# Graph attention and experts on one core: four buffers for broadcast rows, and comparisons placed between additions

## The diff under test

For the wide attends the broadcast rows of local destinations get four buffers (`RB`) instead of two, so that SyncE loads the row of group g + 4 once the comparison of group g is done, where it loaded that of g + 2. The comparison `places` is cut in two halves (`PARTS`). VectorE no longer makes the two comparisons of `hots` and that of `places` ahead of the eight additions: one half of `hots` stands ahead of each of the first two additions, and one half of `places` ahead of each of the next two. The narrow attend keeps two buffers, the whole comparison and its order.

```diff
--- before.py
+++ after.py
@@ -923,9 +923,11 @@
     mid = (G - helped) // 2
     narrow_ = F < D
     MB = 2 if narrow_ else 4
+    PARTS = 1 if narrow_ else 2
+    RB = 2 if narrow_ else 4
     sem = lambda n: c.sem(name + n)
     s_stage, s_M, s_MT, s_er, s_z, s_w = sem("stage"), sem("M"), sem("MT"), sem("er"), sem("z"), sem("w")
-    s_row, s_const = [sem("row0"), sem("row1")], sem("const")
+    s_row, s_const = [sem(f"row{b}") for b in range(RB)], sem("const")
     s_sc, s_main, s_add, s_init = sem("sc"), sem("main"), sem("add"), sem("init")
     s_gat = [c.dma_sem(f"{name}gat{r}") for r in range(R)]
     s_zd, s_sa = sem("zd"), sem("sa")
@@ -933,7 +935,7 @@
         sb = lambda n, sh, dt=F32: c.sb(name + n, sh, dt, ctx)
         idx = sb("idx", [P, R, G], I32)
         ring = sb("ring", [P, R, G, slot])
-        M, MT, row = sb("M", [P, MB, G, P]), sb("MT", [P, 2, G, P]), sb("row", [P, 2, G, P], BF16)
+        M, MT, row = sb("M", [P, MB, G, P]), sb("MT", [P, 2, G, P]), sb("row", [P, RB, G, P], BF16)
         z, wt = sb("z", [P, 2, G, heads]), sb("wt", [P, 2, G, 1])
         ps_const, ps_weights = c.ps(name + "pc", [P, 512], ctx), c.ps(name + "pw", [P, 512], ctx)
         numbers, own_number = ps_const[:, 0:P], ps_const[:, P:P + 1]
@@ -954,25 +956,25 @@
             @block.sync
             def _(sp):
                 def load_row(g, b):
-                    if not below(g, 2):
-                        sp.wait_ge(s_MT, g - 1)
+                    if not below(g, RB):
+                        sp.wait_ge(s_MT, (g - RB + 1) * PARTS)
                     sp.dma_start(row[:, b].rearrange("p k e -> p (k e)"),
                                  edges.locals[at(g * G, G), :].rearrange("k e -> (k e)").partition_broadcast(P)).then_inc(s_row[b], 16)
-                for g in range(2):
+                for g in range(RB):
                     load_row(g, g)
                 if side:
                     side.loads(sp)
 
                 def turn(i):
                     for r in range(R):
-                        load_row(i * R + r + 2, r % 2)
+                        load_row(i * R + r + RB, r % RB)
                         if side:
                             side.store(sp, i, r)
                 loop(sp, TURNS, turn, peel=side.PEEL if side else 0)
                 if side:
                     side.stored(sp)
-                for b in range(2):
-                    sp.wait_ge(s_row[b], (NG // 2 + 1) * 16)
+                for b in range(RB):
+                    sp.wait_ge(s_row[b], (NG // RB + 1) * 16)
 
             @block.gpsimd
             def _(pool):
@@ -1037,7 +1039,7 @@
                             pe.wait_ge(s_z, g)
                     elif not below(g, 2):
                         pe.wait_ge(s_z, g - 1)
-                    pe.wait_ge(s_MT, g + 1)
+                    pe.wait_ge(s_MT, (g + 1) * PARTS)
                     for k in range(G):
                         mm = pe.matmul(ps_e[b][:, k, :], MT[:, b, k, :],
                                        er[:, at(ids[k]), 0:2 * heads].rearrange("p a h -> p (a h)"), start=True, stop=True)
@@ -1079,8 +1081,8 @@
                 if not one:
                     st(v.memset(ring[:, :, :, F + heads:F + heads + 1], 1.0))
 
-                def hots(g, m):
-                    for half in range(2):
+                def hots(g, m, halves=range(2)):
+                    for half in halves:
                         cols = edges.dst_cols[:, at(g * G + 4 * half, 4)].unsqueeze(2).to_broadcast([P, 4, P])
                         v.tensor_tensor(M[:, m, 4 * half:4 * half + 4, :], numbers.unsqueeze(1).to_broadcast([P, 4, P]), cols,
                                         ALU.is_equal).then_inc(s_M, 1)
@@ -1102,15 +1104,18 @@
                     a = acc[:, at(tid), 0:nr].rearrange("p a f -> p (a f)")
                     v.tensor_tensor(a, a, ps_o[k][:, 0:nr], ALU.add).then_inc(s_add, 1)
 
-                def places(b, loaded):
-                    v.wait_ge(s_row[b], loaded * 16)
-                    v.tensor_tensor(MT[:, b].rearrange("p k e -> p (k e)"), row[:, b].rearrange("p k e -> p (k e)"),
-                                    own_number.to_broadcast([P, G * P]), ALU.is_equal).then_inc(s_MT, 1)
+                def places(b, rb, loaded, parts=range(PARTS)):
+                    v.wait_ge(s_row[rb], loaded * 16)
+                    for part in parts:
+                        n = G // PARTS
+                        ks = slice(n * part, n * part + n)
+                        v.tensor_tensor(MT[:, b, ks].rearrange("p k e -> p (k e)"), row[:, rb, ks].rearrange("p k e -> p (k e)"),
+                                        own_number.to_broadcast([P, n * P]), ALU.is_equal).then_inc(s_MT, 1)
                 v.wait_ge(s_const, 2)
                 for g in range(2):
                     if g < MB // 2:
                         hots(g, g)
-                    places(g, 1)
+                    places(g, g, 1)
 
                 def turn(i):
                     for r in range(R):
@@ -1125,10 +1130,14 @@
                         st(v.scalar_tensor_tensor(zb, zb, 0.2, zb, ALU.mult, ALU.max))
                         st.wait()
                         v.tensor_tensor(zb, zb, ps_e[b][:, :, heads:2 * heads], ALU.subtract).then_inc(s_z, 1)
-                        if not narrow_:
-                            hots(g + 2, (r + 2) % MB)
-                        places(r % 2, i * (R // 2) + r // 2 + 2)
+                        rb, loaded = (r + 2) % RB, i * (R // RB) + (r + 2) // RB + 1
+                        if narrow_:
+                            places(r % 2, rb, loaded)
                         for k in range(G):
+                            if k < 2 and not narrow_:
+                                hots(g + 2, (r + 2) % MB, [k])
+                            elif k in (2, 3) and not narrow_:
+                                places(r % 2, rb, loaded, [k - 2])
                             if not (first(i) and r == 0):
                                 add(g - 1, k, ids[k])
                         if side:
```

## The program it belongs to

```python
def gat_layer(h, W, a_src, a_dst, src, dst, concat):
    hp = (h @ W.T).reshape(n, nh, nf)
    e = (hp[src] * a_src).sum(-1) + (hp[dst] * a_dst).sum(-1)
    e = jnp.where(e > 0, e, NEG_SLOPE * e)
    e_max = jax.ops.segment_max(e, dst, num_segments=n)
    ex = jnp.exp(e - e_max[dst])
    e_sum = jax.ops.segment_sum(ex, dst, num_segments=n)
    alpha = ex / (e_sum[dst] + 1e-16)
    out = jax.ops.segment_sum(hp[src] * alpha[..., None], dst, num_segments=n)
```

## Where the time went without the edit

| | us |
|---|---|
| median of 3 executions | 7609.42 |
| lowest, highest | 7582.68, 7612.81 |
| profiled execution, its time | 7594.15 |
| profiled execution, its span | 7592.1 |
| VectorE busy, whole span | 4562.4 (60%) |
| TensorE matmul busy | 5498.8 (72%) |
| GpSimd busy | 4317.8 (57%) |
| granted TensorE clock, mean | 0.782 of full |

### One profiled run, no edit

One profiled execution on the slowest core, in us unless ns is written; L12 is line 12 of the kernel. 1 busy time (PEld: TensorE's weight loads), 2 busy tenths in 40 slices (PEclk: granted clock), 3 DMA queues, 4 the chain that ended last, 5 costly groups with the idle time before them and its releaser, 6 DMA issues. The chain is left out here.

```text
span 7592.1 us, 112683 instructions
## 1 busy us (share of the span) xinstructions
PE 5498.8 (72%) x24830; PEld 4388.4 (58%) x24831; DVE 4562.4 (60%) x10376; ACT 2365.4 (31%) x7955; POOL 4317.8 (57%) x4558
## 2 busy tenths in 40 slices
PE   3677777577777734991788887677777379999993
PEld 2555555455555533661666665566666367777773
DVE  4667767745555573755577777466666545555547
ACT  3333333232222211331444444322222122323220
POOL 0666666166666612003477776377777067777772
PEclk9788777678787856995867777777777589999995
DMA  4444444354444412221454444344444032222257
GB/s 164 127 130 130 128 126 133 107 160 133 138 137 136 140 56 79 69 68 48 122 133 133 133 132 114 108 132 132 132 132 128 8 78 52 57 52 57 52 55 182
DMA packets 477042, 821.88 MB, mean 108 GB/s; under 512 B 101198, under 2 KB 290501, under 8 KB 475376
## 3 DMA queue, kind: packets, MB, share of 16 engines
q0 software_dynamic: 200032, 468.97, 25.9%
q1 hardware_dynamic: 262304, 336.91, 13.9%
q10 hardware_dynamic: 14592, 14.68, 0.6%
HBM read 711.47 MB, written 109.96 MB: 108 GB/s over the span
## 5 line engine op out<-in xcount | busy, mean ns | idle before, releaser
L984 POOL DMA_INDIRECT g_ring<-table,g_idx x3328 | 3149.2, 946 | 1268.9 <-issue 966.3
L1070 PE MATMUL g_po<-g_ring,g_M 128*128 128x257 f32 (+3 forms) x8832 | 2654.8, 458 | 1026.6 <-DVE acc L1103 438.4
L1070 PEld LDWEIGHTS g_po<-g_ring,g_M 128*128 128x128 f32 x8832 | 1898.6, 243 | 1628.7 <-DVE acc L1103 611.8
L1103 DVE TENSOR_TENSOR acc<-acc,g_po 128x257 f32 (+2 forms) x3328 | 1414.5, 425 | 710.7 <-DVE acc L1103 408.9
L984 POOL DMA_INDIRECT g_ring<-tab_s,g_idx x1088 | 1027.5, 944 | 351.9 <-issue 323.6
L1042 PEld LDWEIGHTS g_pe<-er,g_MT 128*128 128x128 f32 x6720 | 905.4, 211 | 135.4 <-issue 102.3
L1107 DVE TENSOR_TENSOR g_MT<-g_row,g_pc 128x1024 f32<-128x1024 bf16 x562 | 682.2, 1214 | 441.3 <-DMA g_row<-e1locals 438.0
L1042 PE MATMUL g_pe<-er,g_MT 128*128 x6720 | 870.1, 265 | 70.2 <-DVE g_MT L1107 46.2
L1020 ACT ACTIVATE g_ring<-g_ring 128x32 f32<-128x32 f32 (+1 forms) x3328 | 772.9, 321 | 6.8
L992 ACT COPY g_idx<-e1src_cols 128x8 int32 (+1 forms) x428 | 84.0, 197 | 1756.9 <-PE g_po L1070 1693.5
L1085 DVE TENSOR_TENSOR g_M<-g_pc,e1dst_cols 128x512 f32<-128x512 f32 x848 | 545.8, 685 | 5.3 <-ACT g_pc L996 5.3
(11 more groups left out here) (373 smaller groups left out, 4797.2 us busy)
## 6 DMA issues: line engine op xcount, KB each, us to landing
g_row<-e1locals SPq DMA_DIRECT2D x424, 256.0 KB, 4.1
g_ring<-table,g_idx POOLq DMA_INDIRECT x3328, 2.8
g_row<-e2locals SPq DMA_DIRECT2D x138, 256.0 KB
y_dram<-v_ys SPq DMA_DIRECT2D x64, 384.0 KB
g_ring<-tab_s,g_idx POOLq DMA_INDIRECT x1088, 2.4
m_y<-y_dram ACTq DMA_DIRECT2D x16, 896.0 KB, 11.3
s_hT<-turned_x SPq DMA_DIRECT2D x98, 128.0 KB, 2.9
m_y<-y_dram SPq DMA_DIRECT2D x12, 896.0 KB, 11.1
```

The lines of the kernel that those rows point to most:

```text
L984: pool.indirect_dma_start(out=ring[:, r, k, 0:width], out_offset=None, in_=table, in_offset=bass.IndirectOffsetOnAxis(ap=idx[:, r, k:k + 1 ...
L1070: pe.matmul(ps_o[k][:, 0:nr], M[:, r % MB, k, :], ring[:, r, k, 0:nr], start=True, stop=True).then_inc(s_main, 1)
L1103: v.tensor_tensor(a, a, ps_o[k][:, 0:nr], ALU.add).then_inc(s_add, 1)
```

## A guess before measuring

GpSimd's gather issue, 10.0 us a group, was taken as the bound in the wide attends. Of 226 us excess (131 + 95), 205 us were counted as gained: 7609 - 205 = 7404 us, range 7365 to 7480.

## On the chip

Run time went down by 3.3%.

The kernel after takes 7357.93 us (median of 4 executions, 7347.96 to 7362.66), the kernel before 7611.11 us in the same comparison (7582.68 to 7618.74): ratio 0.9672, 95% interval 0.9645 to 0.9699. By that ratio 250 us are gone (229 to 270); the two medians lie 253 us apart.

The account below looks back on a forecast made before the run.

Parts of the forecast that it names:

- the floor: Wide attends: GpSimd issues gathers without pause, 10.0 us a group, and sets the pace once the row wait is gone.
- The two stages without side work: Two wide attends with gathers at 1039.7 and 1039.6 us, forecast to stay as they were.
- the rows were late and not slow: Row loads behind SyncE's store come late; rival: transfers slow from competing gathers, nothing won, 7690 us, chance of slower 0.03.
- VectorE would fit under 10.0 us a group: Wide attends with side work: without row wait VectorE needs 9.7 us a group in the first, 8.3 in the second.
- the discount: Gain in the attends with side work counted as 205 us of 226, since the first attend's margin is thin.
- the 226 us: Attends with side work: gathers' excess over GpSimd's pace, 131 + 95 us, all that buffers and order can give.
- the comparisons moved between additions: VectorE in wide attends: they fill some latency gaps, give the first attend room, nothing that counts beside GpSimd.

## Review

### Why the prediction was right in its mechanism and too small in its size

The main cause: in the first two of four wide attention stages a dense product is computed beside the attention, and SyncE both stores its tiles and loads the broadcast rows that VectorE compares, one row for each group of eight gathers. SyncE stood in the wait ahead of that store while the buffer for the next row was already free, 14 us in the place looked at. The load went out too late, and VectorE stood still at every second group (435 us in the profile before). Its turn grew beyond the 10.0 us in which GpSimd issues the eight gathers of a group, and GpSimd had to stop: 1171 and 1134 us for the gathers of a stage that can be issued in 1039 us. After the change all four stages take 1039 us, and 250 us are gone. Four buffers with the old order of VectorE took 7368.8 us against 7622.1 us before; the kernel before with only that store and the fetches behind it moved one group later, two buffers and the old order kept, took 7369.4 us. Either cure alone gives it all.

- The prediction held GpSimd's issue of gathers to be the floor, below which nothing can be won here. That was right. After the change GpSimd waits for little but the 0.30 us between two gathers, and VectorE waits for the gathers, 216 us in 800 us of the second stage. The two stages without side work stayed at 1039 us, as forecast.
- That the rows were late and not slow was right: with the store moved, the wait for these rows fell from 438 us to 6.4 us, with the same two buffers and the same transfers.
- That VectorE would fit under 10.0 us a group once the wait was gone was right, and narrowly so in the first stage: the forecast was 9.7 us, and with four buffers and the old order it had 0.14 us of the 10.0 to spare. The new order widens that to 0.65 us (52.3 us in 800 us).
- The step that failed is the size of the gain, in two terms of the sum. The first is the discount, "205 us of the 226" for a thin margin. Nothing should have been taken off: the prediction itself had VectorE's turn under the floor in both stages, and both reached it (1038.8 and 1038.7 us). The second is the 226 us itself, put down as all that the change could give. It was one execution's figure, read from a profiled run of 7594 us, 17 us below the median of 7611 us; yet the sum subtracted it from a median, 7609 us. A second profile of the kernel before, at 7629 us, had 1193.0 and 1141.2 us in these stages, 252 us over the floor of 1041 us; 29 of the 35 us between the two executions lie in the stages that the change repairs. No execution at the median was profiled, so that the 17 us lie there too is inferred. And the sum left out the drain, the time between the start of a stage's last gather and that of the combine stage behind it, which shortened as well: in the first stage from 33.2 us to 25.0 us, and by 0.6 us in the second. So 226 us, 17 us up to the median and 9 us of drain make 252 us, against 253 us between the medians; and the 21 us of discount, the 17 and the 9 make 47 us, where the forecast was 46 us too long.
- The prediction put the comparisons moved between additions down as nothing that counts beside GpSimd. Beside the four buffers that holds, since GpSimd then sets the pace. By itself the order is not nothing: alone, with two buffers, it took 7413.5 us and gained 209 us, though 338 us of row wait stayed. VectorE's wait of an addition for the one before it fell from 1.02 to 0.52 us a group in the first stage, as the comparisons fill it. The row wait fell from 1.64 to 1.24 us a group; that it did so because the row is needed two additions later fits the program, but was not tested by itself. That was enough to bring the second stage to the floor and the first to 10.42 us a group. So the two halves of the change are not a sum: 253 us and 209 us alone, 250 us together.
- The price of cutting the comparison is in the trace: two halves of 680 ns for one of 1211 ns, 149 ns a group. It costs nothing here, as VectorE waits for gathers longer than that (0.65 us a group in the first stage). The Trainium skill, Perfetto Trace Analysis, section "Optimizing Scalar/DVE Operations", puts the data-access overhead of one VectorE instruction at about 60 ns on SBUF and 125 ns on PSUM. The compared number lies in PSUM, and the trace's 149 ns is the nearer to the second.

In the trace VectorE stood idle at every second group, 4.86 us in the place looked at; the run with the store moved shows that two buffers were room enough, and that the order of SyncE's program was the cause. The Trainium skill, Perfetto Trace Analysis, section "Optimization Strategy", says that the same gap repeating on the engine that should be saturated can mean too little room for the next tile. By that rule one would add buffers; here four of them do cure it, but room was not what was missing.

### What to carry to other kernels

Ask of a late load not only how many buffers it has, but which wait stands ahead of it in its engine's program: more buffers let it be issued further ahead, and moving the foreign wait behind it does the same with no memory. Find the engine that sets the floor (here GpSimd, a constant 10.0 us a group in stages that are not disturbed) and count the gain as what each stage exceeds it by, in the median execution, without a discount where the next engine's turn without its wait fits under the floor. A wait's idle time is not its price: with the new order and two buffers, 217 us of row wait cost the second stage nothing, as VectorE's turn, wait included, was just under 10.0 us.

### What the runs showed that was not expected

The gathers' pace hardly moves, 1038.6 to 1041.2 us for 832 of them in every undisturbed stage of every run, where nothing held GpSimd up; the two stages above that pace differ by 22 and 7 us between two executions of one kernel. And one dependent addition after another on VectorE leaves 0.21 us of idle time, so that additions in a row start 0.63 us apart; with a comparison of 0.68 us between them they start 0.92 us apart (1908.31 and 1909.23 us in the timeline of the kernel after), so the comparison adds 0.29 us in that place.
